# Delta-rule layer on eight cores: the sums of squares of k and q taken from the diagonals of small products on TensorE instead of from squares made on ScalarE

## The chip, the cores and the metric

One Trainium2 chip with its eight cores. Each core runs the same program on one of the eight sequences; nothing is exchanged. The time is that of the slowest core, in microseconds (us). Engines: PE is TensorE's matmul, PEld its weight load, DVE VectorE, ACT ScalarE, POOL GpSimd, SP the engine that issues the DMAs.

## The reference

Input x has 8 sequences of 256 tokens by 256 features. An attention-like layer with a gated delta rule (32 heads of 128 features) is followed by a feed-forward part, a layer norm, a second feed-forward part and another layer norm. The lines that matter here are those of k and q:

```python
q = _short_conv(h @ wq, conv_q)      # silu of a 4-tap convolution along the tokens
k = _short_conv(h @ wk, conv_k)
q = q * rsqrt(sum(q * q) + eps) * 128 ** -0.5     # per token and head, sum over 128 features
k = k * rsqrt(sum(k * k) + eps)
for each token:                      # per head, S is 128 x 128
    S = S * exp(g)
    S = S + beta * k * (v - k S)
    o = q S
```

The kernel does not loop over tokens. It works in chunks of 128 tokens, builds the triangular matrix of the products of the k of a chunk by seven levels of decay (half sizes 1, 2, 4, ... 64), inverts it level by level, and applies it to v. The lengths of k and q are never divided out of the large arrays: the sum of squares of k gives `gamma` (beta over the sum) and `rho`, and that of q gives `sq_eps`, which is used in the last norm of the output.

## The kernel before

Two heads of 256 tokens are one step, so there are 16 steps (`STEPS`) of `COLS` = 512 columns: `CH` = 4 chunks of 128 tokens, with the 128 features of a head on the partitions. The attention part is a software pipeline. `run_slots` calls `slot(t, ...)` on PE, ACT, DVE and POOL, each with an order written out by hand; there is no scheduler, and engines meet only by semaphores. In slot t, four steps are at work: the front (projection, convolution and silu of step t+1), the middle (sums, level 0 and first products of step t), the back (levels 1 to 6 and the inverse of step t-1), and the output (state and output product of steps t-2 and t-3). Three of the slots, the ones called `ahead`, also make the decays of the next four steps.

What one step does around the change, in the order in which it depends:

- ACT `silu(0, f)` writes `ksuf`, `silu(1, f)` writes `q_silu`; ACT `squares(f)` (L844 to L850) squares both into `prods`.
- PE `sums(m)` (L395 to L415): sixteen products of a 32-column block of `ksuf` with the same block of `q_silu` (L406; only the diagonals are used), and sixteen products of `prods` with a column of ones (L412), 64 tokens by 8 equal columns each. All go into PSUM bank `MB[1]`, and `sums_mm` tells it.
- DVE `norms(m)` (L1116 to L1134) reads them: `sk` and `sq_eps` (L1125, L1126), the diagonal of the q-k blocks by a mask into `low` (L1127), the reciprocal `rk` (L1130) and `gamma` (L1132), which sets `sums_ready`.
- Behind `norms` on DVE stand `level_kq(5, b)` (L1155; it scales `kq` by the decay totals once PE's level 5, L446, has been made), `turn_x(4, b)` (L1213), and then the convolution taps of q and v (L1108).
- PE after `sums(m)`: `inverse_p(4)` (L473), the q projection (L391), level 5 (L446), `inverse_xt(4)` (L515), the v projection (L391), level 6 (L451), `inverse_p(5)` (L478), the turn of v (L421), `inverse_x` (L495), and level 0 of the middle step (the L442 that follows). That last one writes the bank of the levels again, and so waits for ACT to have copied level 6.
- ACT meanwhile: last tap of q (L826), `copy_xt(4)` (L871), `copy_high(5)` (L905), `spread_x` (L857; it needs `turn_x(4)` of DVE), last tap of v (L826), `copy_high(6)` (L910).
- POOL meanwhile: level 5 of `ksuf` (L1391, released by the same L446), a product of totals (L1394), `first_q` (L1407: q times decay, 512 columns), and `first_x` (needs `gamma`).

Of the kernel before, what the change touches and what calls it, by code (L numbers as in the profile page):

```python
# [16 lines left out]
ALU = mybir.AluOpType  # L17
ACT = mybir.ActivationFunctionType
# [25 lines left out]
QK = 2 * CH * GAP  # L44
# [66 lines left out]
def attention(nc, ins, ctx, bank, x_sb, y_sb, ident, n2w, powers, onorm, ffn_w):  # L111
# [66 lines left out]
    ksuf = sb("ksuf", [P, 2, COLS])  # L178
    q_silu = sb("q_silu", [P, COLS])
    v_silu = sb("v_silu", [P, COLS])  # L180
    kq = sb("kq", [P, 4, 2, COLS])
    prods = sb("prods", [P, 2, COLS])
    totals = sb("totals", [P, COLS])
    sk = sb("sk", [P, CH])
    rk = sb("rk", [P, CH])
    gamma = sb("gamma", [P, 2, CH])
    rho = sb("rho", [P, CH])
    sq_eps = sb("sq_eps", [P, 4, CH])
# [28 lines left out]
    decay_ready, squares_ready = sem("decay_ready"), sem("squares_ready")  # L217
# [26 lines left out]
    def ab_view(l):  # L244
        n, i = (CH, HB) if l < LOW else (CH, BLK) if l == LOW else (CH // 2, HALF)
        return AB[:, 0:2 * n * i].rearrange("p (k n i) -> p k n i", k=2, n=n)

# [28 lines left out]
    with nc.Block() as block:  # L276
# [77 lines left out]
        def _(pe):  # L354
# [40 lines left out]
            def sums(s):  # L395

                if s == 0:
                    pe.wait_ge(low_copied, 2)
                    pe.wait_ge(beta_tanh, 1)
                    pe.wait_ge(const_set, 3)  # L400
                pe.wait_ge(squares_ready, s + 1)
                need(pe, y_added, 2 * (s - 2))
                for n in range(CH):
                    for b, rows in enumerate(blocks):
                        c = QK + n * BLK
                        pe.matmul(MB[1][rows, c:c + BLK], block_cols(ksuf[:, s % 2, :], n, b),  # L406
                                  block_cols(q_silu, n, b), start=True, stop=True)
# [378 lines left out]
        def _(act):  # L786
# [43 lines left out]
            def silu(i, s):  # L830

                act.wait_ge(conv_ready[i], s + 1)
                if i == 0:
                    need(act, k_turned, s - 1)
                if i == 1:
                    need(act, squares_ready, s)
                    need(act, sums_mm, s)
                    need(act, kq_init, s)
                if i == 2:
                    need(act, v_turned, s)  # L840
                dst = (ksuf[:, s % 2, :], q_silu[:, :], v_silu[:, :])[i]
                act.activation(dst, conv[:, i, :], ACT.Silu).then_inc(silu_ready[i], 1)  # L842

            def squares(s):  # L844

                act.wait_ge(silu_ready[0], s + 1)
                act.wait_ge(silu_ready[1], s + 1)
                need(act, sums_mm, s)
                act.activation(prods[:, 0, :], ksuf[:, s % 2, :], ACT.Square)
                act.activation(prods[:, 1, :], q_silu[:, :], ACT.Square).then_inc(squares_ready, 1)  # L850
# [114 lines left out]
            def slot(t, front, middle, back, outp, last, ahead):  # L965
# [59 lines left out]
                if front:  # L1025
                    silu(0, f)
                    squares(f)
# [31 lines left out]
            squares(0)  # L1059
# [10 lines left out]
            squares(1)  # L1070
# [4 lines left out]
        def _(dve):  # L1075
# [40 lines left out]
            def norms(s):  # L1116

                dve.wait_ge(sums_mm, s + 1)
                need(dve, rho_ready, s)
                need(dve, x_init, s)  # L1120
                need(dve, bt_full, s - 1)
                kk, qq = (MB[1][:, GAP * CH * a:GAP * CH * (a + 1)].rearrange("p (n g) -> p n g", g=GAP)[:, :, 0]
                          for a in range(2))
                qk = MB[1][:, QK:QK + CH * BLK].rearrange("p (n i) -> p n i", n=CH)
# [252 lines left out]
        def _(pool):  # L1377
# [24 lines left out]
            def first_q(s):  # L1402

                pool.wait_ge(decay_ready, s + 1)
                pool.wait_ge(silu_ready[1], s + 1)
                pool.wait_ge(k_init, s + 1)
                pool.tensor_tensor(kq[:, s % 4, 1, :], q_silu[:, :], decay_of(s), ALU.mult).then_inc(kq_init, 1)  # L1407
# [288 lines left out]
```

## Time and profile before

| | |
|---|---|
| median of 3 runs | 554.84 us (550.07 to 565.55) |
| profiled execution | 553.41 us |
| its span on the slowest core (core 6) | 551.6 us |
| spans of the eight cores | 540.9 to 551.6 us |
| mean granted TensorE clock, by core | 0.912 to 0.956 |

| engine, core 6 | busy | share of the span |
|---|---|---|
| PE | 494.4 us | 90% |
| PEld | 405.2 us | 73% |
| DVE | 385.8 us | 70% |
| ACT | 295.7 us | 54% |
| POOL | 233.7 us | 42% |

All rows are of core 6. Starts are in us from the start of the span. A float32 matmul of the code stands as two records in the trace, so sixteen matmuls are "x32". PE's ends are modelled and its groups overlap, so the price of a group on PE is best read from its start to the start of the next. "[0.34 <-ACT high L910]" at the end of a row is the idle time of the engine before it, and what ended that.

### The profile page before, as it was taken

The numbers are of one execution on the slowest core, as the hardware profiler recorded it, in microseconds if no ns is written. First come the engines' busy times: TensorE is split into PE (matmuls) and PEld (weight loads), VectorE is DVE, ScalarE is ACT, GpSimd is POOL, SyncE is SP. The second block draws the span as 40 slices with busy tenths as digits, with TensorE's granted clock in tenths as the row PEclk, the third lists the DMA queues.
The fourth block names the chain that finished last, engine by engine and source line by source line (L and its number), as shares of the span: only waits on it lengthen the run. The fifth ranks groups of instructions, "written<-read, shape, count | busy, mean of one in ns | idle before, by whom it ended". The sixth has DMA issues, their size and how long they took to land. (4 is left out here: it accounts for less than half of the span.)

```text
span 551.6 us, 26179 instructions; the slowest of 8 cores (540.9 to 551.6 us)
## 1 busy us (share of the span) xinstructions
PE 494.4 (90%) x11158; PEld 405.2 (73%) x11158; DVE 385.8 (70%) x1026; ACT 295.7 (54%) x751; POOL 233.7 (42%) x320
## 2 busy tenths in 40 slices
PE   6967999898989998999988989998998998889995
PEld 6755777677767866887877767877786877778883
DVE  1877669897868798778886988886789655133324
ACT  3733556974637569556564787564556442521010
POOL 3053354455464644555645445546365563110000
PEclk9978789999999999799999999999799988898887
DMA  7983011121212111212120211121100000000000
GB/s 213 301 260 102 6 48 41 31 71 32 72 29 87 48 39 31 71 32 71 32 88 25 61 31 60 33 61 32 60 14 22 24 2 4 2 1 1 0 1 19
DMA packets 23395, 29.79 MB, mean 54 GB/s; under 512 B 4656, under 2 KB 15856, under 8 KB 23280
## 3 DMA queue, kind: packets, MB, share of 16 engines
q1 hardware_dynamic: 23280, 28.11, 17.1%
q8 instruction: 89, 1.46, 1.1%
q14 instruction: 26, 0.21, 0.1%
HBM read 27.84 MB, written 0.26 MB: 51 GB/s over the span
## 5 line engine op out<-in xcount | busy, mean ns | idle before, releaser
L1391 POOL TENSOR_TENSOR ksuf<-ksuf,totals 128x256 f32<-128x256 f32 x96 | 68.5, 713 | 168.7 <-PE bank L442 93.4
L1108 DVE SCALAR_TENSOR_TENSOR conv<-bank,conv_all,conv 128x253 f32<-128x253 f32 (+2 forms) x288 | 124.7, 474 | 8.5 <-issue 0.4
L391 PE MATMUL bank<-hT,w_qkv 128*128 128x256 f32 x384 | 101.4, 411 | 0.0
L391 PEld LDWEIGHTS bank<-hT,w_qkv 128*128 128x128 f32 x384 | 73.7, 202 | 11.1
L1155 DVE TENSOR_TENSOR kq<-kq,totals 128x512 f32<-128x512 f32 x96 | 71.2, 742 | 15.2 <-PE bank L446 15.0
L826 ACT ACTIVATE conv<-bank,conv_all 128x256 f32<-128x256 f32 x96 | 40.0, 470 | 39.7 <-PE bank L391 39.2
L442 PE MATMUL bank<-kq,ksuf 128*32 128x32 f32 x2560 | 38.5, 200 | 8.4 <-ACT high L910 4.7
L871 ACT ACTIVATE X_low<-bank 128x64 f32<-128x64 f32 x64 | 14.3, 224 | 58.1 <-PE bank L515 56.3
L515 PE MATMUL bank<-X_low,IP_low 32*32 32x16 f32 x2048 | 30.6, 181 | 12.6 <-issue 7.6
L442 PEld LDWEIGHTS bank<-kq,ksuf 128*32 128x32 f32 x2560 | 29.4, 112 | 16.1 <-issue 13.2
L92 PE MATMUL bank<-ident 128*128 128x128 f32 x178 | 31.4, 325 | 8.1 <-DMA ident<-in_identity 3.8
L1391 POOL TENSOR_TENSOR ksuf<-ksuf,decay 128x256 f32<-128x256 f32 x16 | 19.6, 1228 | 44.2 <-DVE kq L1155 41.8
L515 PEld LDWEIGHTS bank<-X_low,IP_low 32*32 32x32 f32 x2048 | 24.3, 108 | 18.7 <-issue 13.0
L1174 DVE COPY_PREDICATED low<-masks_low,bank 128x128 f32<-128x128 int32 x80 | 27.6, 345 | 14.1 <-PE bank L442 13.9
L1394 POOL TENSOR_TENSOR totals<-totals 128x128 f32<-128x128 f32 (+4 forms) x80 | 36.3, 453 | 0.0
L473 PE MATMUL bank<-X_low,low 32*32 32x16 f32 x2048 | 29.8, 183 | 6.8 <-DVE X_low L1213 5.1
L615 PE MATMUL bank<-w_on,z_T 128*128 128x256 f32 x128 | 34.5, 392 | 1.5 <-issue 1.5
L473 PEld LDWEIGHTS bank<-X_low,low 32*32 32x32 f32 x2048 | 23.6, 110 | 16.0 <-issue 12.5
L92 PEld LDWEIGHTS bank<-ident 128*128 128x128 f32 x178 | 27.5, 229 | 10.4 <-DMA ident<-in_identity 3.8
L1223 DVE SCALAR_TENSOR_TENSOR y_sb<-bank,f_norm,y_sb 128x256 f32<-128x256 f32 x64 | 27.9, 478 | 7.6 <-PE bank L615 6.1
L1213 DVE STREAM_TRANSPOSE X_low<-X_low 128x128 f32<-128x128 f32 x64 | 19.7, 307 | 14.1 <-ACT X_low L871 13.6
L1400 POOL TENSOR_TENSOR kq<-ksuf,decay 128x512 f32<-128x512 f32 x16 | 20.4, 1272 | 19.6 <-ACT ksuf L842 19.6
(162 smaller groups left out, 1028.1 us busy)
## 6 DMA issues: line engine op xcount, KB each, us to landing
w_qkv<-in_w_qkv SPq DMA_DIRECT2D x48, 256.0 KB, 3.7
w_o<-in_wo SPq DMA_DIRECT2D x16, 256.0 KB, 2.7
w<-in_w SPq DMA_DIRECT2D x3, 1024.0 KB, 11.0
g_b<-in_g_b SPq DMA_DIRECT2D x16, 128.0 KB, 2.2
f_b<-in_f_b SPq DMA_DIRECT2D x13, 128.0 KB, 3.6
gate_T<-in_gate SPq DMA_DIRECT2D x1, 704.0 KB, 12.2
up_T<-in_up SPq DMA_DIRECT2D x1, 704.0 KB, 10.8
down_T<-in_down SPq DMA_DIRECT2D x1, 640.0 KB, 10.9
```

Of the source, the lines that this page charges most:

```text
L92: pe.matmul(into[:, 0:P], ident[:, :], ident[:, :], start=True, stop=True)
L391: mm = pe.matmul(projected(i, s)[:, e * S:(e + 1) * S], w_qkv[:, s % 2, i, k, e * HD:(e + 1) * HD], hT[:, k, :], start=(k == 0), stop=(k = ...
L442: mm = pe.matmul(ab_view(l)[c:c + BLK, :, n, :], block_cols(ksuf[:, s % 2, :], n, c // BLK), halves_of_two(kq[:, j, :, n * P + c:n * P + c ...
L473: mm = pe.matmul(PB[rows, n * HB:(n + 1) * HB], low[rows, l, n * BLK:(n + 1) * BLK], halves(X_low[rows, s % 2, 0, n * BLK:(n + 1) * BLK], ...
L515: mm = pe.matmul(XTB[rows, n * HB:(n + 1) * HB], IP_low[rows, l - 1, n * BLK:(n + 1) * BLK], halves(X_low[rows, s % 2, 1, n * BLK:(n + 1) ...
L615: mm = pe.matmul(MB[1][:, n * D:(n + 1) * D], z_T[:, chunk(2 * i + n)], w_on[:, i, :], start=True, stop=True)
L826: op = act.activation(conv[:, i, e * S:(e + 1) * S], projected(i, s)[:, e * S:(e + 1) * S], ACT.Copy, scale=conv_all[:, i, head, TAPS - 1: ...
L1108: op = dve.scalar_tensor_tensor(out=acc, in0=projected(i, s)[:, e * S:(e + 1) * S - back], scalar=conv_all[:, i, head, TAPS - 1 - back:TAP ...
L1155: dve.tensor_tensor(view, view, tot.unsqueeze(1).unsqueeze(3).to_broadcast([P, 2, r, m]), ALU.mult).then_inc(kq_up, 1)
L1223: op = dve.scalar_tensor_tensor(out=y, in0=MB[1][:, n * D:(n + 1) * D], scalar=f_norm[:, 2 * i + n:2 * i + n + 1], in1=y, op0=ALU.mult, op ...
L1391: pool.tensor_tensor(view, view, right.unsqueeze(2).to_broadcast([P, right.shape[1], m]), ALU.mult).then_inc(ks_up, 1)
L1394: pool.tensor_tensor(total(s, l + 1), tot[:, :, 0], tot[:, :, 1], ALU.mult).then_inc(total_up, 1)
```

## The change

ACT's `squares` is gone, and with it `prods` and the semaphore `squares_ready`. `ksuf` and `q_silu` now lie in one tile `ksuf_q`, so that one matmul can read a block of both as its moving operand, and `q_silu` has two buffers. PE's sixteen k-q products now move 2 x 32 columns (k and q against k), and sixteen products of 32 columns (q against q) take the place of the sixteen with the ones. DVE's `norms` takes the diagonals of all three by a mask: one operation over 8 x 32 columns for the squares (with eps added, so the sum over the diagonal has eps in it once), the old one for the q-k blocks, then a sum over each block of 32. `silu(1, s)` waits for the sums and the q product of two steps before, not one.

```diff
-                pe.wait_ge(squares_ready, s + 1)
+                pe.wait_ge(silu_ready[0], s + 1)
+                pe.wait_ge(silu_ready[1], s + 1)
...
-                        c = QK + n * BLK
-                        pe.matmul(MB[1][rows, c:c + BLK], block_cols(ksuf[:, s % 2, :], n, b),
-                                  block_cols(q_silu, n, b), start=True, stop=True)
+                        pe.matmul(diagonals()[rows, 1:3, n, :], block_cols(ksuf[:, s % 2, :], n, b),
+                                  ksuf_q[:, :, s % 2, n * P + b * BLK:n * P + (b + 1) * BLK], start=True, stop=True)
                 for n in range(CH):
-                    for a in range(2):
-                        for r in (0, HALF):
-                            c = GAP * (CH * a + n)
-                            mm = pe.matmul(MB[1][r:r + HALF, c:c + GAP], prods[:, a, n * P + r:n * P + r + HALF], ones[:, :],
-                                           start=True, stop=True)
+                    for b, rows in enumerate(blocks):
+                        mm = pe.matmul(diagonals()[rows, 0, n, :], block_cols(q_silu[:, s % 2, :], n, b),
+                                       block_cols(q_silu[:, s % 2, :], n, b), start=True, stop=True)
...
-            def squares(s):
-
-                act.wait_ge(silu_ready[0], s + 1)
-                act.wait_ge(silu_ready[1], s + 1)
-                need(act, sums_mm, s)
-                act.activation(prods[:, 0, :], ksuf[:, s % 2, :], ACT.Square)
-                act.activation(prods[:, 1, :], q_silu[:, :], ACT.Square).then_inc(squares_ready, 1)
...
-                dve.tensor_scalar(sk[:, :], kk, EPS, None, ALU.add)
-                dve.tensor_scalar(sq_eps[:, s % 4, :], qq, EPS, 4 * HD * EPS, ALU.add, ALU.mult)
-                dve.tensor_tensor(low[:, LOW + s % 2, :].rearrange("p (n i) -> p n i", n=CH), qk,
-                                  eye_blocks[:, :].unsqueeze(1).to_broadcast([P, CH, BLK]), ALU.mult).then_inc(bt_init, 1)
+                eye = eye_blocks[:, :].unsqueeze(1).to_broadcast([P, CH, BLK])
+                eyes = eye_blocks[:, :].unsqueeze(1).to_broadcast([P, 2 * CH, BLK])
+                dve.scalar_tensor_tensor(out=squares[:, :, :], in0=MB[1][:, 0:2 * CH * BLK].rearrange("p (r i) -> p r i", i=BLK),
+                                         scalar=EPS, in1=eyes, op0=ALU.add, op1=ALU.mult)
+                dve.tensor_tensor(low[:, LOW + s % 2, :].rearrange("p (n i) -> p n i", n=CH), diagonals()[:, 2, :, :], eye,
+                                  ALU.mult).then_inc(bt_init, 1)
                 dve.drain()
+                dve.tensor_reduce(sums_eps[:, :], squares[:, :, :], mybir.AxisListType.X, ALU.add)
+                dve.drain()
+                dve.tensor_scalar(sq_eps[:, s % 4, :], sums_eps[:, 0:CH], 4 * HD * EPS, None, ALU.mult)
                 dve.reciprocal(rk[:, :], sk[:, :])
```

On DVE, in the first full slot (the same in all that follow), the end of the k taps (`conv`), `norms`, and what stands behind it; before:

```order
L1182 SCALAR_TENSOR_TENSOR IP_low<-bank,eye_low 128x4x16
L1125 TENSOR_SCALAR sk<-bank 128x4
L1126 TENSOR_SCALAR sq_eps<-bank 128x4
L1127 TENSOR_TENSOR low<-bank,eye_blocks 128x128
L1130 RECIPROCAL rk<-sk 128x4
L1132 TENSOR_TENSOR gamma<-rk,beta_all 128x4
L1155 TENSOR_TENSOR kq<-kq,totals 128x16x32
L1213 STREAM_TRANSPOSE X_low<-X_low 128x128
```

and after:

```order
L1174 SCALAR_TENSOR_TENSOR IP_low<-bank,eye_low 128x4x16
L1114 SCALAR_TENSOR_TENSOR squares<-bank,eye_blocks 128x256
L1116 TENSOR_TENSOR low<-bank,eye_blocks 128x128
L1119 TENSOR_REDUCE sums_eps<-squares 128x8
L1121 TENSOR_SCALAR sq_eps<-sums_eps 128x4
L1122 RECIPROCAL rk<-sums_eps 128x4
L1124 TENSOR_TENSOR gamma<-rk,beta_all 128x4
L1147 TENSOR_TENSOR kq<-kq,totals 128x16x32
L1205 STREAM_TRANSPOSE X_low<-X_low 128x128
```

Nothing moved; one operation of 4 columns went, and one of 256 columns and a sum over 256 columns came ahead of `gamma` and `kq`. The same place of the slot on PE, from the output products (L591, L593) to the sums, before:

```order
L591 MATMUL bank<-high,u_tok 128x128 x2
L593 MATMUL bank<-kq,state 128x128
L406 MATMUL bank<-q_silu,ksuf 32x32 x16
L412 MATMUL bank<-ones,prods 64x8 x16
```

and after:

```order
L593 MATMUL bank<-high,u_tok 128x128 x2
L595 MATMUL bank<-kq,state 128x128
L410 MATMUL bank<-ksuf_q 32x2x32 x16
L414 MATMUL bank<-ksuf_q 32x32 x16
```

The number of matmuls is the same, 32; their shapes are others.

## Rows read from the trace of the kernel before

**Rows 1.** Page, part 1: busy time and share by engine
```profile
PE 494.4 (90%) x11158; PEld 405.2 (73%) x11158; DVE 385.8 (70%) x1026; ACT 295.7 (54%) x751; POOL 233.7 (42%) x320
```

**Rows 2.** Windows, two slots: length; PE, PEld, DVE, ACT, POOL busy; clock; DMA
```profile
166.47:190.72 24.25, 23.78 (x672) 19.59 (x671) 20.86 (x57) 15.22 (x42) 12.75 (x18) 1.00 0.22 64
223.07:250.73 27.66, 26.48 (x671) 21.73 (x670) 20.61 (x57) 15.17 (x41) 14.19 (x20) 0.90 0.17 51
```

**Rows 3.** Timeline of PE, slot of 166.47: start, us, instruction, idle before
```profile
166.47 0.46 PE L406 MATMUL bank<-q_silu,ksuf 128*32 128x32 f32 x32
166.86 1.10 PE L412 MATMUL bank<-ones,prods 128*64 128x8 f32 x32
167.89 0.44 PE L473 MATMUL bank<-X_low,low 32*32 32x16 f32 x32
...
170.18 0.64 PE L446 MATMUL bank<-kq,ksuf 128*32 128x64 f32 x16
170.76 0.44 PE L515 MATMUL bank<-X_low,IP_low 32*32 32x16 f32 x32
...
175.51 0.46 PE L442 MATMUL bank<-kq,ksuf 128*32 128x32 f32 x32 [0.34 <-ACT high L910]
```

**Rows 4.** Timeline of DVE, the same slot
```profile
169.98 0.15 DVE L1125 TENSOR_SCALAR sk<-bank 128x4 f32<-128x4 f32 x1
...
170.12 0.28 DVE L1127 TENSOR_TENSOR low<-bank,eye_blocks 128x128 f32<-128x128 f32 x1
170.49 0.18 DVE L1130 RECIPROCAL rk<-sk 128x4 f32<-128x4 f32 x1
170.75 0.17 DVE L1132 TENSOR_TENSOR gamma<-rk,beta_all 128x4 f32<-128x4 f32 x1
170.87 0.69 DVE L1155 TENSOR_TENSOR kq<-kq,totals 128x512 f32<-128x512 f32 x1
171.53 0.31 DVE L1213 STREAM_TRANSPOSE X_low<-X_low 128x128 f32<-128x128 f32 x1
```

**Rows 5.** Timeline of ACT, the same slot
```profile
171.39 0.74 ACT L905 ACTIVATE high<-bank 32x256 f32<-32x256 f32 x2
172.16 1.69 ACT L857 ACTIVATE X<-X_low 32x256 f32<-32x256 f32 x4
...
174.61 0.76 ACT L910 ACTIVATE high<-bank 64x256 f32<-64x256 f32 x2
```

**Rows 6.** Timeline of PE, slot of 223.07, at a low granted clock
```profile
223.07 0.66 PE L406 MATMUL bank<-q_silu,ksuf 128*32 128x32 f32 x32
223.65 1.88 PE L412 MATMUL bank<-ones,prods 128*64 128x8 f32 x32
225.47 0.62 PE L473 MATMUL bank<-X_low,low 32*32 32x16 f32 x32
```

**Rows 7.** Groups by shape: count, busy us, mean ns, idle before
```profile
L1621 DVE SCALAR_TENSOR_TENSOR f_t<-f_th,bank 128x256 f32<-128x256 f32 x13 | 5.5, 421 | 27.5 <-ACT f_th L1587 27.5
L1230 DVE TENSOR_TENSOR r<-r_tok,bank 128x256 f32<-128x256 f32 x16 | 6.5, 409 | 0.0
L850 ACT ACTIVATE prods<-q_silu 128x512 f32<-128x512 f32 x16 | 9.8, 613 | 0.0
```

**Rows 8.** Timeline of POOL: the slot of 166.47, then later in it
```profile
170.92 1.12 POOL L1391 TENSOR_TENSOR ksuf<-ksuf,totals 128x256 f32<-128x256 f32 x1 [5.10 <-PE bank L446]
...
172.17 1.27 POOL L1407 TENSOR_TENSOR kq<-q_silu,decay 128x512 f32<-128x512 f32 x1
...
186.11 0.64 POOL L1391 TENSOR_TENSOR ksuf<-ksuf,totals 128x256 f32<-128x256 f32 x1 [1.71 <-PE bank L442]
```

**Rows 9.** Timeline of DVE at that later place
```profile
186.14 1.15 DVE L1155 TENSOR_TENSOR kq<-kq,totals 128x512 f32<-128x512 f32 x1
```

**Rows 10.** Waits: who waited for whom; us in total, times, longest
```profile
DVE kq L1155 <- PE bank L446: 15.0, 13, 3.4
```

**Rows 11.** Timeline of PE, the first sums of the kernel
```profile
30.32 0.46 PE L406 MATMUL bank<-q_silu,ksuf 128*32 128x32 f32 x32 [0.69 <-ACT prods L850]
```

More of the change, by code:

```diff
@@ L43 @@
 GAP = 8
-QK = 2 * CH * GAP
 FFN_LOADS = 12
@@ L177, in attention @@
     conv = sb("conv", [P, 3, COLS])
-    ksuf = sb("ksuf", [P, 2, COLS])
-    q_silu = sb("q_silu", [P, COLS])
+    ksuf_q = sb("ksuf_q", [P, 2, 2, COLS])
+    ksuf, q_silu = ksuf_q[:, 0, :, :], ksuf_q[:, 1, :, :]
     v_silu = sb("v_silu", [P, COLS])
     kq = sb("kq", [P, 4, 2, COLS])
-    prods = sb("prods", [P, 2, COLS])
     totals = sb("totals", [P, COLS])
-    sk = sb("sk", [P, CH])
+    sums_eps = sb("sums_eps", [P, 2 * CH])
+    sk = sums_eps[:, CH:2 * CH]
     rk = sb("rk", [P, CH])
@@ L187, in attention @@
     rho = sb("rho", [P, CH])
+    squares = sb("squares", [P, 2 * CH, BLK])
     sq_eps = sb("sq_eps", [P, 4, CH])
@@ L216, in attention @@
     silu_ready = [sem(f"{x}_silu") for x in "kqv"]
-    decay_ready, squares_ready = sem("decay_ready"), sem("squares_ready")
+    decay_ready = sem("decay_ready")
     sums_mm, sums_ready, rho_ready = sem("sums_mm"), sem("sums_ready"), sem("rho_ready")
@@ L246, in ab_view, with diagonals @@
         return AB[:, 0:2 * n * i].rearrange("p (k n i) -> p k n i", k=2, n=n)
+    def diagonals():
+        return MB[1][:, 0:3 * CH * BLK].rearrange("p (k n i) -> p k n i", k=3, n=CH)
     blocks = [slice(b * BLK, (b + 1) * BLK) for b in range(P // BLK)]
@@ L835, in silu @@
                 if i == 1:
-                    need(act, squares_ready, s)
-                    need(act, sums_mm, s)
-                    need(act, kq_init, s)
+                    need(act, sums_mm, s - 1)
+                    need(act, kq_init, s - 1)
                 if i == 2:
                     need(act, v_turned, s)
-                dst = (ksuf[:, s % 2, :], q_silu[:, :], v_silu[:, :])[i]
+                dst = (ksuf[:, s % 2, :], q_silu[:, s % 2, :], v_silu[:, :])[i]
                 act.activation(dst, conv[:, i, :], ACT.Silu).then_inc(silu_ready[i], 1)
-            def squares(s):
-                act.wait_ge(silu_ready[0], s + 1)
-                act.wait_ge(silu_ready[1], s + 1)
-                need(act, sums_mm, s)
-                act.activation(prods[:, 0, :], ksuf[:, s % 2, :], ACT.Square)
-                act.activation(prods[:, 1, :], q_silu[:, :], ACT.Square).then_inc(squares_ready, 1)
             def spread_x(s):
@@ L1026, in slot @@
                     silu(0, f)
-                    squares(f)
                 if middle:
@@ L1058, in _ @@
             silu(1, 0)
-            squares(0)
             act.wait_ge(const_in, 16 * CONSTANTS)
@@ L1069, in _ @@
             copy_xt(2, 0)
-            squares(1)
             copy_xt(3, 0)
@@ L1121, in norms @@
                 need(dve, bt_full, s - 1)
-                kk, qq = (MB[1][:, GAP * CH * a:GAP * CH * (a + 1)].rearrange("p (n g) -> p n g", g=GAP)[:, :, 0]
-                          for a in range(2))
-                qk = MB[1][:, QK:QK + CH * BLK].rearrange("p (n i) -> p n i", n=CH)
-                dve.tensor_scalar(sk[:, :], kk, EPS, None, ALU.add)
-                dve.tensor_scalar(sq_eps[:, s % 4, :], qq, EPS, 4 * HD * EPS, ALU.add, ALU.mult)
-                dve.tensor_tensor(low[:, LOW + s % 2, :].rearrange("p (n i) -> p n i", n=CH), qk,
-                                  eye_blocks[:, :].unsqueeze(1).to_broadcast([P, CH, BLK]), ALU.mult).then_inc(bt_init, 1)
+                eye = eye_blocks[:, :].unsqueeze(1).to_broadcast([P, CH, BLK])
[4 more added lines that the diff above has]
+                                  ALU.mult).then_inc(bt_init, 1)
                 dve.drain()
+                dve.tensor_reduce(sums_eps[:, :], squares[:, :, :], mybir.AxisListType.X, ALU.add)
+                dve.drain()
+                dve.tensor_scalar(sq_eps[:, s % 4, :], sums_eps[:, 0:CH], 4 * HD * EPS, None, ALU.mult)
                 dve.reciprocal(rk[:, :], sk[:, :])
@@ L1406, in first_q @@
                 pool.wait_ge(k_init, s + 1)
-                pool.tensor_tensor(kq[:, s % 4, 1, :], q_silu[:, :], decay_of(s), ALU.mult).then_inc(kq_init, 1)
+                pool.tensor_tensor(kq[:, s % 4, 1, :], q_silu[:, s % 2, :], decay_of(s), ALU.mult).then_inc(kq_init, 1)
             def output_norms(s):
```

## The prediction

> **What bounds the kernel now.** The page's busy shares come first: PE 90%, DVE 70%, ACT 54% [rows 1]. So PE sets the pace, and 1.2 us less on ACT is by itself worth nothing. Then the windows, one per slot: a slot with the clock fully granted takes 24.25 us, of which PE is busy 23.78; one with a mean granted clock of 0.90 takes 27.66 [rows 2]. Then the timelines of the four engines over the stretch from the sums (L406) to level 0 (L442). I call their starts T = 166.47 and p0 = 175.51 [rows 3]. The reader is to see that two chains run side by side here and meet on ACT:
>
> - PE's: sums, `inverse_p(4)`, projection, level 5 (L446). ACT copies it (L905), then `spread_x` (L857) starts at 172.16, one after the other without a gap; copying v's last tap and level 6 (L910) ends at 175.37, and PE's p0, which has idled 0.34 us for it, follows [rows 3, 5].
> - DVE's: `norms` from 169.98, `kq` of level 5 at 170.87, `turn_x(4)` at 171.53, ended 171.84 [rows 4]. `spread_x` needs this too, and it is ready 0.32 us before ACT is (172.16 - 171.84).
>
> So in the best slots DVE has 0.32 us to spare on the way to p0, and PE has none.
>
> **PE's part.** From start to start, the k-q products take 0.39 us and those with the ones 1.03: 1.42 together [rows 3]. New are sixteen products of 2 x 32 moving columns and sixteen of 32. The second kind is the old L406: 0.39. For the first there are two bounds. Below: as the same sixteen with half the columns, 0.39. Above: level 5 makes eight products of 64 columns in 0.58 [rows 3], on two column groups; sixteen one behind the other would be 1.16. But the new ones go round four groups, which should run beside each other as those of L406 do, so I take 0.58. New sum 0.97, **saved 0.45 us** per step (bounds 0.64 saved, 0.13 lost). At the low clock the old pair takes 2.40 (0.58 + 1.82) [rows 6]; with 0.58 + 2 x 0.58 for the new one, 0.66 is saved.
>
> The Trainium skill ("TensorEngine Tiling (Array Packing)", Instruction Overhead) says that a matmul has a fixed overhead of some 60 cycles, so that one column costs as much as sixty. By that rule the widening from 32 to 64 is nearly free and the lower bound holds: 0.64 saved instead of 0.45, 3 us more over sixteen steps if PE alone decided.
>
> **DVE's part.** Old: from the start of `norms` (169.98) to `kq` (170.87), 0.89 us [rows 4]. New, start to start: the masked squares, 256 columns out of PSUM, 0.42 as L1621 [rows 7], of which 0.34 pass before the next starts (a 0.15 us operation without a drain behind it lets the next start after 0.07); the q-k diagonal and drain 0.37 [rows 4]; the sum over 256 columns of SBUF: the trace has no such operation; nearest is L1230, 256 columns, 0.41 [rows 7], plus 0.09 of drain, 0.50 (bounds: 0.28 as L1127's 128 columns, 0.6); `sq_eps` 0.07; the reciprocal and drain 0.26, `gamma` 0.12 [rows 4]. Sum 1.66: **added 0.77 us** (0.55 to 0.9). Queued behind it: `kq` and `turn_x(4)`, for which PE's level 6, its `inverse_p(5)`, and ACT's `spread_x` wait, then the taps. That is more than the 0.32 to spare.
>
> **The collision.** POOL starts level 5 of `ksuf` when L446 is done, at 170.92, and its q product (1.27 us, L1407) at 172.17 [rows 8]. Before, DVE's `kq` went 0.05 us ahead of it. What happens otherwise is shown at 186.11: POOL had started first, and DVE's `kq`, 0.69 alone, took 1.15 (0.64 - 0.03 is POOL's remainder) [rows 8, 9]; and when DVE is first, POOL's 0.64 becomes 1.12 [rows 8]. These operations, with two operands in SBUF, run one after the other, whole. `gamma` (two small SBUF operands) should be held in the same way. The Trainium skill ("GPSIMD Engine Reference", Specifications) says the same: GpSimd shares its SBUF interfaces with VectorE, and contends with VectorE instructions of two SBUF inputs. The trace agrees, by 1.15 against 0.69.
>
> Now the slot of 166.47 again, after the change. POOL's level 5 starts 0.45 earlier, 170.47; alone it takes 0.64, the totals 0.16, so the q product runs 171.24 to 172.51. `gamma` is ready at 169.98 + 1.54 = 171.52, in the middle of it. It waits till about 172.5, `kq` runs to 173.3, `turn_x(4)` to 173.6: `spread_x` starts at 173.6 instead of 172.16, and p0 comes **1.44 us later**. Without the collision it would be 171.84 + 0.77 = 172.61, 0.45 later. Either way PE's saving turns into a longer wait at level 6 and p0.
>
> This holds where L446 is early. Where PE is held up between T and L446, `kq` waited for it: 13 times, 15.0 us, the longest 3.4 [rows 10]. The long ones are slots at the low clock, three on this core. The rest average about half a microsecond. With such a wait of over about 0.4 us, POOL's q product starts after `gamma` (171.24 + 0.4 - 171.52 is over zero), `kq` gets in ahead of it, and the two chains come out about even with before. Of the eleven slots at full clock I take six as collisions.
>
> **The sum**, against the profiled execution (553.4 us; 1.4 below the median shown, 554.8):
> - six slots x 1.44: +8.6
> - five slots about even: +0.5
> - three slots at the low clock, where PE's saving is kept: 3 x 0.66 = -2.0
> - the first sums, where PE idles 0.69 for the squares [rows 11]; the longer `norms` takes its part back: -0.3
> - the clock: each collision gives PE over 1.5 us more of idle time between stretches of small products. Before, the slot of 223.07 at a mean clock of 0.90 cost 3.4 us over the other [rows 2]. I add one such stretch: +3.4 (bounds 0 and four, 13.6).
>
> Together +10.2: 563.6, I say **564 us**, 1.7% above the median shown.
>
> ACT's 2 x 0.61 us [rows 7] are free: behind the squares stand a copy and a tap that wait for PE anyway. The wider buffers and the looser waits of `silu(1)` cost nothing; nothing waited there. If that cover were missing it would be a gain, at most the 0.69 at the start.
>
> **Rivals.**
> 1. PE decides (faster). If the sum over 256 columns is cheap, `gamma` gets ahead of POOL's q product, and DVE's slack grows through PE's own short holds, the saving is kept: 16 x 0.45 to 0.64 and 0.7 at the start, 8 to 11 us: 543 to 546. It needs `norms` to grow by less than its 0.32 of slack less the saving, so it is hardly open in slots like that of 166.47 [rows 3, 4]; only held-up slots speak for it.
> 2. Late DVE without collision. `gamma` on four columns slips between POOL's operations. Then +0.45 in six slots, 0 in five, -2.3 for the rest: 2.7 - 2.3, so 554.
> 3. Every full-clock slot collides and the clock falls often (slower). If the time that PE loses to its own holds moves elsewhere, L446 is early in all eleven slots: 11 x 1.44 = 15.8, less 2.3, and two low stretches 6.8: +20, 574. The Trainium skill ("TensorE: Matmul & The Clock Gate", The HAM clock gate) has the clock gated by how busy PE has been; by that rule more idle time means more stretches at half clock, which is this case. What speaks against it: the row of waits shows that L446 is often late.
> 4. Nothing on PE is saved, as the wide products take the upper bound (1.16): L446 0.13 later, the q product from 171.82, after `gamma`. Then DVE's 0.77 less 0.32 is what is left, +0.45 in six slots and 0.13 in the rest: 557.
>
> **The numbers.** My forecast, half the slots colliding (557 to 571), has 0.42; rival 1 0.12, rival 2 0.13, rival 3 0.23, rival 4 0.10. Over 2% above 554.8 is above 566: all of rival 3 and somewhat under half of the forecast, 0.42. Over 2% below, under 544, is about half of rival 1 and little else: 0.08. Within 2%, which is about what a measurement of this kernel can tell from no change: 0.50. The range of 8 in 10 leaves out half of rival 1 and the far part of rival 3: 547 to 578.
>
> **What would show it.** In the profile after: the sums pair from start to start 0.97 us on PE (0.78 by the rule of the skill); the time from the first operation of `norms` to `kq` 1.66 us where nothing holds it and about 2.6 where POOL's q product runs; `gamma` or `kq` with a stretched duration beside that product; PE idle before level 6 and before p0, released by DVE and ACT; p0 10.5 us after T, against 9.04 [rows 3]. The forecast falls if `kq` still waits for L446 in most slots, if `gamma` takes 0.17 beside a running POOL product, or if the slots get shorter at the same clock.

## Result, and the profile after

| | before | after |
|---|---|---|
| median of the runs of one call | 556.54 us (550.07 to 565.55) | 573.21 us (571.16 to 578.21) |
| ratio | 1 | 1.033, interval 1.021 to 1.044 |
| profiled execution | 553.4 us | 571.2 us, span 569.3 |
| mean granted clock over the span, cores 0 to 7 | 0.912 to 0.956 | 0.889 to 0.944 |

The kernel became 3.3% slower, 16.7 us by the medians, where the forecast was 1.7%. Whatever the kernel, some executions have cores at a lower granted clock for longer; the ratios leave these out, and of the traces only that of e1 is of such an execution.

The page of the kernel after, parts 1 and 5, slowest core (core 3); the first line answers to [rows 1]:

```profile
PE 506.9 (89%) x11158; PEld 409.6 (72%) x11158; DVE 410.6 (72%) x1042; ACT 278.7 (49%) x719; POOL 232.8 (41%) x320
...
L1147 DVE TENSOR_TENSOR kq<-kq,totals 128x512 f32<-128x512 f32 x96 | 72.5, 755 | 2.5 <-PE bank L448 1.9
...
L850 ACT ACTIVATE X<-X_low 32x256 f32<-32x256 f32 x64 | 26.5, 414 | 15.4 <-DVE X_low L1205 14.8
```

ACT is relieved by 17 us and DVE loaded by 25. PE is busy for 12.5 us more, but that compares two different cores: the slowest was core 6 before and is core 3 now, which was granted 0.81 of the clock in much of its first 180 us. On core 6, PE is busy for 486.4 us now against 494.4. The page alone doesn't show what the clock did; the middle of the run, below, does. `kq` of DVE, which had waited 15.0 us for level 5 of PE [rows 10], now waits 1.9: DVE is the late one. `spread_x` (L850 now, L857 before) waits 14.8 us for `turn_x`.

Timeline of PE after, core 3, from the sums (T = 403.83) to level 0 (p0 = 414.26), and the projection behind it; it answers to [rows 3]:

```profile
403.83 0.65 PE L410 MATMUL bank<-ksuf_q 128*32 128x64 f32 x32
404.30 0.48 PE L414 MATMUL bank<-ksuf_q 128*32 128x32 f32 x32
404.71 0.44 PE L475 MATMUL bank<-X_low,low 32*32 32x16 f32 x32
405.37 1.99 PE L395 MATMUL bank<-hT,w_qkv 128*128 128x256 f32 x8 [0.22 <-ACT gate_th L919]
407.30 0.64 PE L448 MATMUL bank<-kq,ksuf_q 128*32 128x64 f32 x16
...
410.71 0.66 PE L453 MATMUL bank<-kq,ksuf_q 128*32 128x128 f32 x16 [0.48 <-DVE kq L1147]
...
413.78 0.43 PE L497 MATMUL bank<-minus_P,X_low 32*32 32x32 f32 x8 [1.45 <-DVE minus_P L1179]
414.26 0.46 PE L444 MATMUL bank<-kq,ksuf_q 128*32 128x32 f32 x32
...
416.84 0.67 PE L528 MATMUL bank<-X,Pm_last 128*32 128x64 f32 x16
417.44 3.01 PE L395 MATMUL bank<-hT,w_qkv 128*128 128x256 f32 x8
```

The two kinds of sums take 0.88 us from start to start (403.83 to 404.71) instead of 1.42. Then PE waits 0.48 us for `kq` and 1.45 us for `minus_P`, the step `one_minus_p(5)` of DVE, and p0 is at T + 10.43. Eight products of a projection took 1.99 us ahead of these waits and 3.01 behind them. The same step before, in the slot of [rows 3], on DVE and on PE:

```profile
174.40 0.28 DVE L1187 TENSOR_SCALAR minus_P<-bank 128x128 f32<-128x128 f32 x1
```

```profile
174.74 0.43 PE L495 MATMUL bank<-minus_P,X_low 32*32 32x32 f32 x8
```

There `minus_P` ended at 174.68, 0.06 us ahead of `inverse_x`: DVE had next to nothing to spare at this step.

Timelines of DVE and of POOL in the same stretch; they answer to [rows 4] and [rows 8]:

```profile
407.35 0.42 DVE L1114 SCALAR_TENSOR_TENSOR squares<-bank,eye_blocks 128x256 f32<-128x256 f32 x1
407.68 0.28 DVE L1116 TENSOR_TENSOR low<-bank,eye_blocks 128x128 f32<-128x128 f32 x1
408.06 0.42 DVE L1119 TENSOR_REDUCE sums_eps<-squares 128x8 f32<-128x256 f32 x1
408.55 0.17 DVE L1121 TENSOR_SCALAR sq_eps<-sums_eps 128x4 f32<-128x4 f32 x1
408.63 0.17 DVE L1122 RECIPROCAL rk<-sums_eps 128x4 f32<-128x4 f32 x1
408.87 1.18 DVE L1124 TENSOR_TENSOR gamma<-rk,beta_all 128x4 f32<-128x4 f32 x1
409.98 0.68 DVE L1147 TENSOR_TENSOR kq<-kq,totals 128x512 f32<-128x512 f32 x1
410.58 0.30 DVE L1205 STREAM_TRANSPOSE X_low<-X_low 128x128 f32<-128x128 f32 x1
```

```profile
408.03 0.62 POOL L1383 TENSOR_TENSOR ksuf_q<-ksuf_q,totals 128x256 f32<-128x256 f32 x1 [3.51 <-PE bank L448]
408.61 0.20 POOL L1386 TENSOR_TENSOR totals<-totals 128x8 f32<-128x8 f32 x1
408.77 1.27 POOL L1399 TENSOR_TENSOR kq<-ksuf_q,decay 128x512 f32<-128x512 f32 x1
```

`gamma`, 0.17 us before [rows 4], lasts 1.18: it starts 0.10 us after POOL's q product and ends with it (410.05 and 410.04). This is the forecast collision. It is seen (`gamma` over 1 us) in 7 to 9 of the fourteen slots in the middle of the run on each of the eight cores, 9 on this one. Most of the others aren't free either: there POOL's level 5 holds `gamma` for 0.3 to 0.6 us, or `kq` takes about 1.1.

Windows of the same slot, ahead of p0 and behind it, columns as in [rows 2]:

```profile
403.83:414.26 10.43, 8.23 (x205) 6.33 (x205) 9.78 (x25) 6.24 (x17) 4.85 (x7) 1.00 0.28 78
414.26:431.16 16.90, 16.83 (x467) 13.61 (x467) 12.91 (x34) 7.91 (x24) 8.49 (x12) 0.90 0.04 12
```

and the same two stretches before, in the slot of [rows 3]:

```profile
166.47:175.51 9.04, 8.63 (x205) 6.89 (x205) 8.41 (x24) 6.21 (x17) 4.25 (x6) 1.00 0.39 120
175.51:190.72 15.21, 15.16 (x467) 12.70 (x467) 12.46 (x34) 9.01 (x26) 8.51 (x12) 1.00 0.12 31
```

The first part lost 1.39 us: PE idles 1.79 longer (2.20 against 0.41) and is busy 0.40 less. The second has the same 467 products and next to no idle time either, and lost 1.69 at a mean clock of 0.90: a stretch at the lower level, 1.2 GHz, follows p0. So of 3.08 us in this slot more than half is the clock. (The slot of [rows 3] is the shortest of before, so 3.08 is more than a slot lost on average.)

Counted in the granted clock between 80 and 430 us, over the eight cores, there are 3.8 stretches at half clock per core before (17.5 us) and 8.9 after (34.8 us). Where they begin says more than their number: of the 65 that begin in this time after the change, 52 begin between T + 9.8 and T + 12.6, around p0 and behind the two waits; of the 23 before, none does.

From the sums of step 2 to those of step 15, thirteen slots, the mean core takes 375.7 us instead of 358.3, 17.4 more; ahead of them and behind them nothing is lost. In these slots PE idles 13.8 us more, the shorter sums give back 13 x 0.54 = 7.0, and 21.9 us more pass at half clock, which cost at most half of that, 10.9. Together these make 17.7.

### The profile page after: what moved, and what is told of

It reads as the page before. It is cut to its first block and busy times, and to the rows that moved or that the text cites. A ratio compares the mean times of both kernels' runs of the same rounds, so it can differ in the third digit from the quotient of the medians.

```text
span 569.3 us, 26149 instructions; the slowest of 8 cores (557.6 to 569.3 us)
## 1 busy us (share of the span) xinstructions
PE 506.9 (89%) x11158; PEld 409.6 (72%) x11158; DVE 410.6 (72%) x1042; ACT 278.7 (49%) x719; POOL 232.8 (41%) x320
## 5 line engine op out<-in xcount | busy, mean ns | idle before, releaser
L1383 POOL TENSOR_TENSOR ksuf_q<-ksuf_q,totals 128x256 f32<-128x256 f32 x96 | 63.2, 658 | 180.7 <-PE bank L444 109.6
L395 PE MATMUL bank<-hT,w_qkv 128*128 128x256 f32 x384 | 107.5, 429 | 0.8 <-ACT gate_th L919 0.4
L395 PEld LDWEIGHTS bank<-hT,w_qkv 128*128 128x128 f32 x384 | 77.1, 211 | 14.4 <-issue 1.4
L1147 DVE TENSOR_TENSOR kq<-kq,totals 128x512 f32<-128x512 f32 x96 | 72.5, 755 | 2.5 <-PE bank L448 1.9
L444 PE MATMUL bank<-kq,ksuf_q 128*32 128x32 f32 x2560 | 39.7, 204 | 3.7 <-POOL ksuf_q L1383 1.5
L1383 POOL TENSOR_TENSOR ksuf_q<-ksuf_q,decay 128x256 f32<-128x256 f32 x16 | 19.6, 1225 | 54.7 <-DVE kq L1147 51.8
L444 PEld LDWEIGHTS bank<-kq,ksuf_q 128*32 128x32 f32 x2560 | 30.5, 116 | 12.2 <-issue 5.2
L617 PE MATMUL bank<-w_on,z_T 128*128 128x256 f32 x128 | 36.4, 410 | 0.0
L475 PEld LDWEIGHTS bank<-X_low,low 32*32 32x32 f32 x2048 | 23.8, 111 | 16.6 <-issue 12.1
L850 ACT ACTIVATE X<-X_low 32x256 f32<-32x256 f32 x64 | 26.5, 414 | 15.4 <-DVE X_low L1205 14.8
L1174 DVE SCALAR_TENSOR_TENSOR IP_low<-bank,eye_low 128x64 f32<-128x64 f32 x64 | 14.1, 220 | 21.3 <-PE bank L475 21.0
## 6 DMA issues: line engine op xcount, KB each, us to landing
up_T<-in_up SPq DMA_DIRECT2D x1, 704.0 KB, 11.8
down_T<-in_down SPq DMA_DIRECT2D x1, 640.0 KB, 12.6
```

The lines of the kernel that those rows point to most:

```text
L395: mm = pe.matmul(projected(i, s)[:, e * S:(e + 1) * S], w_qkv[:, s % 2, i, k, e * HD:(e + 1) * HD], hT[:, k, :], start=(k == 0), stop=(k = ...
L444: mm = pe.matmul(ab_view(l)[c:c + BLK, :, n, :], block_cols(ksuf[:, s % 2, :], n, c // BLK), halves_of_two(kq[:, j, :, n * P + c:n * P + c ...
L475: mm = pe.matmul(PB[rows, n * HB:(n + 1) * HB], low[rows, l, n * BLK:(n + 1) * BLK], halves(X_low[rows, s % 2, 0, n * BLK:(n + 1) * BLK], ...
L617: mm = pe.matmul(MB[1][:, n * D:(n + 1) * D], z_T[:, chunk(2 * i + n)], w_on[:, i, :], start=True, stop=True)
L1147: dve.tensor_tensor(view, view, tot.unsqueeze(1).unsqueeze(3).to_broadcast([P, 2, r, m]), ALU.mult).then_inc(kq_up, 1)
L1383: pool.tensor_tensor(view, view, right.unsqueeze(2).to_broadcast([P, right.shape[1], m]), ALU.mult).then_inc(ks_up, 1)
```

## Experiments

Their diffs are against the kernel named. Ratios are to the kernel before, run in the same call, with the interval; kernels of one call (e1 to e4, e5 to e8, e9 to e11) shared a chip. "Half clock" is stretches per core, and us, between 80 and 430 us, each from one profiled execution. "Clock" is the mean granted clock of all cores over the executions behind the ratio, and next to it that of the kernel before in the same call; for "after" that of before is not on record.

| run | ratio | interval | half clock | clock, and of before |
|---|---|---|---|---|
| after | 1.033 | 1.021 to 1.044 | 8.9, 34.8 | 0.921 |
| e1_gamma_first | 1.021 | 1.016 to 1.026 | 6.8, 25.2 | 0.943, 0.953 |
| e2_short_norms | 0.995 | 0.990 to 1.000 | 4.8, 16.6 | 0.961, 0.953 |
| e3_fill_idle | 1.020 | 1.013 to 1.026 | 3.1, 9.5 | 0.963, 0.953 |
| e4_long_norms_before | 1.037 | 1.029 to 1.044 | 7.5, 35.9 | 0.929, 0.953 |
| e5_q_early | 1.006 | 1.000 to 1.013 | 6.6, 24.7 | 0.947, 0.946 |
| e6_q_early_fill | 0.994 | 0.989 to 0.999 | 3.6, 14.9 | 0.957, 0.946 |
| e7_squares_kept | 1.039 | 1.019 to 1.058 | 11.8, 45.5 | 0.927, 0.946 |
| e8_before_fill | 1.008 | 1.003 to 1.013 | 4.9, 26.0 | 0.943, 0.946 |
| e9_before_q_early | 1.006 | 1.002 to 1.010 | 4.6, 22.8 | 0.945, 0.948 |
| e10_short_norms_q_early | 0.990 | 0.985 to 0.995 | 4.1, 13.3 | 0.957, 0.948 |
| e11_norms_late | 1.054 | 1.045 to 1.063 | 13.8, 53.6 | 0.916, 0.948 |

**e1: take the q product out of `gamma`'s way on POOL.** Against after:

```diff
-                    first_q(b)
                     first_x(b)
+                    first_q(b)
```

> The changed kernel, with one thing moved: on POOL, first_x (which waits for gamma) stands ahead of first_q, the product of q and decay of 1.27 us, so that this product can't begin before gamma has been made. The work on every engine is the same. My theory (gamma and the kq behind it are held by that long POOL product, which an earlier L446 lets in first): gamma takes 0.16 us again in every slot instead of up to 1.22, kq of level 5 begins about 5.2 us after the sums, level 0 begins 9.5 us after them in slots where PE isn't held up (10.4 in the changed kernel), there are fewer stretches at half clock, about 4 per core in the middle of the kernel instead of 8, and the time is 0 to 4 us over the kernel before: a ratio of 1.00 to 1.01. The rival (the longer norms on DVE by itself, its 0.77 us in each of sixteen steps, is what costs, whoever it meets): 1.025 to 1.035, as the changed kernel.

Timeline of DVE, then of POOL, in the slot with T = 309.35:

```profile
314.39 0.16 DVE L1124 TENSOR_TENSOR gamma<-rk,beta_all 128x4 f32<-128x4 f32 x1
314.49 0.69 DVE L1147 TENSOR_TENSOR kq<-kq,totals 128x512 f32<-128x512 f32 x1
```

```profile
314.63 0.81 POOL L1423 TENSOR_TENSOR X_low<-eye_blocks,gamma 128x128 f32<-128x128 f32 x1 [0.30 <-DVE gamma L1124]
315.41 1.27 POOL L1399 TENSOR_TENSOR kq<-ksuf_q,decay 128x512 f32<-128x512 f32 x1
```

`gamma` is back at 0.16 us and p0 at T + 9.45 in such slots, as expected, and in no slot does it take over 0.62 us; so the long stretch of `gamma` was POOL's q product. The time, 1.021, missed both the 1.00 to 1.01 expected and the rival's 1.025 to 1.035: 6.8 half-clock stretches per core are left where four were expected, and 27 of the 49 that begin in the middle of the run still begin behind the wait at p0.

**e2: PE's change without DVE's longer `norms`.** Against after; the sums of squares are left out, one column of each block stands for them:

```diff
-                dve.scalar_tensor_tensor(out=squares[...], in0=diagonals()[:, 0:2, ...], ... ALU.mult)
...
-                dve.tensor_reduce(sums_eps[...], squares[...], mybir.AxisListType.X, ALU.add)
+                dve.tensor_scalar(sk[:, :], diagonals()[:, 1, :, 0], 1.0, None, ALU.max)
+                dve.tensor_scalar(sq_eps[:, s % 4, :], diagonals()[:, 0, :, 0], 1.0, 4 * HD * EPS, ALU.max, ALU.mult)
```

> The changed kernel with the old number and sizes of operations in norms: sk and sq_eps are taken from the first column of each 32-column block, bounded below by 1, instead of from the masked diagonal and its sum. So the sums of squares are left out of the computation; PE's and ACT's part of the change stays. My theory: gamma begins 4.28 us after the sums and stays ahead of the long POOL product, but it meets POOL's level 5, which now starts at 4.2 and takes 0.62, so kq begins at about 4.9 and the earlier L446 brings little: level 0 begins about 9.1 after the sums in free slots (9.04 before). Time 549 to 557 where before is 556, ratio 0.985 to 1.00. The rival (PE alone decides, as its 90% of the span suggest): 16 times 0.54 us less, level 0 at 8.5, ratio 0.98 or less.

Timeline of DVE, slot with T = 299.97:

```profile
303.99 0.18 DVE L1118 RECIPROCAL rk<-sums_eps 128x4 f32<-128x4 f32 x1
304.25 0.56 DVE L1120 TENSOR_TENSOR gamma<-rk,beta_all 128x4 f32<-128x4 f32 x1
304.73 0.68 DVE L1143 TENSOR_TENSOR kq<-kq,totals 128x512 f32<-128x512 f32 x1
```

As expected, 0.995: with DVE's old `norms` the change costs nothing, its wider buffers and looser waits included. `gamma` meets the end of POOL's level 5 (0.56 us), p0 is at T + 9.05 to 9.06 in the slots that run free. That also says that PE's 0.54 us per slot is kept only in part: p0 stands where it stood, at T + 9.04 [rows 3]. The 16.7 us are DVE's 0.77 us per slot and what follows from it.

**e3: PE kept busy in its two new waits.** Against after:

```diff
+                if front and back:
+                    keep_warm(pe, 2, XB, ident)
                 if back:
                     pairs_level(6, b)
...
                 if middle:
                     turn_v(m)
+                if front and back:
+                    keep_warm(pe, 4, XB, ident)
```

> The changed kernel, with products that nobody reads put on PE where it now waits: two of 128 x 128 ahead of level 6 and four ahead of inverse_x, in all full slots. It gives PE more work and nothing else. My theory (a part of the loss, about half, is the clock: each stretch of idle time ahead of level 6 and of inverse_x is followed by one at half clock): the stretches at half clock fall from about 8 per core to about 4 in the middle of the kernel, and the time falls by 4 to 10 us against the changed kernel, ratio 1.01 to 1.025 against before. The rival (the clock follows from something else and the loss is the waiting itself): as many stretches as in the changed kernel and a ratio of 1.03 to 1.04.

Window from 80 to 430 us on core 6, of before, after and this kernel:

```profile
80.00:430.00 350.00, 323.38 (x8481) 261.98 (x8483) 285.12 (x761) 222.79 (x567) 178.88 (x241) 0.98 0.16 47
```

```profile
80.00:430.00 350.00, 314.59 (x8153) 251.33 (x8152) 290.38 (x736) 200.92 (x519) 170.44 (x231) 0.95 0.17 46
```

```profile
80.00:430.00 350.00, 321.35 (x8413) 264.46 (x8406) 294.17 (x747) 203.63 (x526) 171.77 (x233) 0.99 0.17 47
```

The collision stays (`gamma` over 1 us in 9 to 12 of fourteen slots per core, p0 at T + 10.43 and later), the clock goes from 0.95 to 0.99, the half-clock stretches from 8.9 to 3.1 per core, and none of those left begins between T + 9.8 and T + 12.6. So it is the idle time in these two waits that brings the stretches behind p0. Its price is less sure from this run alone: 1.020 against 1.033 is 1.3%, but the two intervals overlap, and the added products aren't free. e5 and e6, run in one call, price it better.

**e4: DVE's longer `norms` alone, in the kernel before.** The new operations run beside the old ones, and their result isn't used. PE and ACT are as before:

```diff
+                dve.scalar_tensor_tensor(out=squares_all[...], in0=MB[1][...], scalar=EPS, in1=eyes, ALU.add, ALU.mult)
                 dve.tensor_tensor(low...)
                 dve.drain()
+                dve.tensor_reduce(spare[:, :], squares_all[:, :, :], mybir.AxisListType.X, ALU.add)
+                dve.tensor_scalar(sk...)
+                dve.tensor_scalar(sq_eps...)
```

> The kernel before, with DVE's part of the change alone: the masked operation over 256 columns and the sum over them are made in norms and not used; 0.84 us more on DVE, PE and ACT as before. My theory: gamma is ready 5.1 us after the sums, when POOL's level 5 (from 4.45) ends, and it and kq get in ahead of the long product, as that can start only at 5.3: kq at about 5.4 and level 0 0.65 later in free slots, even in held ones. Time 4 to 8 us over before, ratio 1.007 to 1.015, and clearly less than the changed kernel, although PE's saving isn't in it. The rival (the longer norms alone): at least as slow as the changed kernel, 1.03 to 1.045, since PE's saving is missing.

A miss: 1.037, as slow as the whole change, and where the rival had it. Timelines of DVE and POOL, slot with T = 405.94:

```profile
411.04 0.16 DVE L1139 TENSOR_TENSOR gamma<-rk,beta_all 128x4 f32<-128x4 f32 x1
411.15 1.79 DVE L1162 TENSOR_TENSOR kq<-kq,totals 128x512 f32<-128x512 f32 x1
412.86 0.30 DVE L1220 STREAM_TRANSPOSE X_low<-X_low 128x128 f32<-128x128 f32 x1
```

```profile
410.97 0.20 POOL L1401 TENSOR_TENSOR totals<-totals 128x8 f32<-128x8 f32 x1
411.13 1.26 POOL L1414 TENSOR_TENSOR kq<-q_silu,decay 128x512 f32<-128x512 f32 x1
```

I had expected no collision here, since PE is no earlier. But here `kq` itself comes 0.02 us after POOL's q product and takes 1.79 us instead of 0.69. It does so in four slots of this core (5, 10, 11, 13, counted from 0), with p0 at T + 10.6. In two others (6, 8) `kq` is the first by 0.1 us, POOL's product takes 1.72 instead, and p0 is at T + 9.5. Over the eight cores, `kq` takes over 1 us in 42 of 112 slots. So about a tenth of a microsecond in the order decides 1.1 us, and the collision needs only DVE's longer `norms`, not PE's saving.

**e5: q product out of the way altogether**, ahead of POOL's level 5, when its inputs have long been there. Against after:

```diff
                 if back:
                     first_k(b)
+                    first_q(b)
                 if outp:
                     level(5, o)
                 if back:
-                    first_q(b)
                     first_x(b)
```

> The changed kernel, with POOL's long product (q times decay) put right behind first_k and ahead of level 5 of ksuf, where POOL used to idle about 4 us; all work is as in the changed kernel. It is the other way to keep gamma clear of that product, and level 6 and rho on POOL come earlier by it as well. Theory, as it stands after the first four runs (three parts: the collision, the longer norms, and the stretches at half clock that both bring): as e1, gamma 0.16 to 0.5 us, level 0 at 9.4 to 9.7 us after the sums in free slots, ratio 1.010 to 1.025. If the order of POOL's work had done something else in e1 (such as first_x coming earlier), this one keeps the loss of the changed kernel, 1.03.

1.006 against 1.033: this order takes back 2.6%, more than was expected (1.010 to 1.025). Timeline of PE, slot with T = 308.18:

```profile
314.51 0.66 PE L453 MATMUL bank<-kq,ksuf_q 128*32 128x128 f32 x16
...
317.13 0.43 PE L497 MATMUL bank<-minus_P,X_low 32*32 32x32 f32 x8 [1.01 <-DVE minus_P L1179]
317.62 0.46 PE L444 MATMUL bank<-kq,ksuf_q 128*32 128x32 f32 x32
```

p0 is at T + 9.44, but PE still idles 1.01 us for `minus_P`, and 6.6 half-clock stretches per core are left. e1 and e5 both clear `gamma` of the long product, yet e1's ratio took back only 1.2%. About half of that gap is in what the ratios divide by: in the executions that the ratios use, e1 took 560.5 us and e5 556.7 (medians), while the kernel before took 548.2 in e1's call and 554.0 in e5's. So the collision's price is 1.2% to 2.6%, and not better known.

**e6: e5 with PE kept busy**, `keep_warm` 1 before level 6 and 3 before `inverse_x`, at the places of e3.

> e5 and products that nobody reads on PE: one of 128 x 128 ahead of level 6 and three ahead of inverse_x. Theory of three parts: with the collision gone and the clock held up, only the 0.45 us per slot of the longer norms are left, less the sums' 0.5 us where PE decides: ratio 0.995 to 1.010, with 2 to 4 stretches at half clock per core in the middle. If collision and clock are one cause told twice (the clock falling only after a collision), it is as e5.

0.994, interval 0.989 to 0.999, with 3.6 stretches, none of them beginning between T + 9.8 and T + 12.6, where 27 of e5's 49 begin: within 1% of before, and just below the range expected. Against e5 in the same call it is 1.3% faster (1.006 to 0.994, the intervals don't overlap), with the collision gone in both: this is the price of the lower clock that the remaining idle time brings, less what the added products cost. So collision and clock are not one cause told twice.

**e7: ACT's squares put back** into after, unused (`act.activation(prods..., ACT.Square)` twice per step).

> The changed kernel with ACT's two squares put back in their old place, their results unused and nobody waiting for them. Theory: ACT's 1.2 us per step are worth nothing, ratio as in the changed kernel, 1.025 to 1.04. The rival (ACT's relief gave something back): 5 us or more slower than the changed kernel, 1.04 or more.

1.039 (1.019 to 1.058) against 1.033 (1.021 to 1.044): no difference that can be measured, to within some 2%. Nothing speaks against the forecast that ACT's 1.2 us per step is free.

**e8 and e9: what the two remedies do to the kernel before.** e8 has one `keep_warm` before `inverse_x`, e9 the order of e5.

> The kernel before with one product of 128 x 128 that nobody reads ahead of inverse_x in all full slots. It is the control for e3 and e6: does such work help without the change too? Theory: PE idles there only some 0.4 us and the clock falls in about 3 stretches per core anyway, so it gains nothing: ratio 0.995 to 1.005, 2 to 4 stretches. If it gains over 1%, the fills of e3 and e6 show nothing of the change.

> The kernel before, with POOL's product of q and decay moved ahead of its level 5 of ksuf, as in e5, and nothing else. It is the control for e5: what is that order worth without the change? Theory: before, gamma and kq never met that product, so nothing is gained: ratio 0.995 to 1.005. If it gains over 1%, what e5 took back isn't the collision that the change brought.

1.008 and 1.006, both slightly slower and both just above their expectation; e8's clock is no higher than that of before (0.943 and 0.946). Neither is a gain of its own, so what the two remedies take back in e3 to e6 is what the change had brought. e8's filling is smaller than that of e3 (two and four products) and e6 (one and three); more of it was not tried in the kernel before.

**e10: e2 with the order of e5.** The sums of squares are left out as in e2.

> e2 (the changed kernel with norms as short as before, the sums of squares left out) with POOL's product early as in e5. It prices PE's part of the change with the smallest norms and no long POOL product behind them. Theory: what is left on DVE's side, z, the k taps, one_minus_p and norms, ends only 4.4 us after the sums, and gamma and kq still meet POOL's level 5 (0.62 us from 4.2 on): level 0 at 9.05 in free slots, so PE's 0.54 us per step come through only in held slots: ratio 0.985 to 0.998. The rival that PE's saving was all there to be had: 0.98 or less.

0.990 (0.985 to 0.995), as expected. This is the most that PE's and ACT's saving brings when DVE pays nothing: 5 us, not the 8.6 of 16 x 0.54.

**e11: `norms` behind the urgent work.** e5, with `level_kq(5)` and `turn_x(4)` ahead of `norms`:

```diff
-                if middle:
-                    norms(m)
                 if back:
                     level_kq(5, b)
                     turn_x(4, b)
+                if middle:
+                    norms(m)
```

> e5 with norms moved behind kq of level 5 and turn_x(4) on DVE, so that neither level 6 nor spread_x waits for it. Theory: the 0.77 us are still ahead of one_minus_p(5), for which PE's inverse_x waits right before level 0; kq begins at 4.2 after the sums and spread_x at 5.2, but the taps of q are 1.2 us later than in e5, so inverse_x comes at 9.6 and level 0 at 10.1 instead of 9.45: ratio 1.01 to 1.03. The rival (only what stands ahead of kq counts): level 0 at 8.6 to 9.0 and a ratio under 1.00.

1.054, slower than after itself and than the 1.03 that was the upper end expected; the place of the loss was right. Waits of this kernel, then of after (us in total, times, longest):

```profile
PE bank L497 <- DVE minus_P L1179: 24.1, 15, 2.0
```

```profile
PE bank L497 <- DVE minus_P L1179: 13.3, 13, 1.6
```

`kq` and `turn_x` were as early as wanted, and it didn't help: `minus_P` comes behind `norms` and six taps in any order, and `kq` now waits for level 5 while DVE has nothing else to do. With p0 at T + 10.0 to 11.0 and 13.8 half-clock stretches per core, 75 of 104 beginning between T + 9.8 and T + 12.6, it is also the plainest case of idle PE and low clock together.

## Why the prediction was right or wrong

The time, 573.2 us, lies in the range (547 to 578), but it is 9.2 us above the forecast: the loss was nearly twice the one forecast, and the time lies where rival 3 put it (574). The chances leaned to "within 2%" (0.50), and slower by over 2% (0.42) is what happened.

- **PE's pair of sums.** It was 0.97 us forecast, 0.88 measured in free slots; 0.54 saved instead of 0.45. The rule of the Trainium skill ("TensorEngine Tiling (Array Packing)", Instruction Overhead) gave 0.78. The widened kind takes 0.47 from start to start, between its bound of 0.39 and the 0.58 that I took: the second half of the columns is not free, but cheap.
- **DVE's `norms`.** From its first operation to `kq` 1.66 us forecast. Where nothing holds it, e5 (T = 308.18) shows `kq` at T + 5.14 and the first operation at T + 3.52, 1.62. The reduction over 256 columns takes 0.42, as the nearest row of before [rows 7] had it.
- **The collision.** Right in place and size: `gamma` ready at T + 5.04 (5.05 was worked out), held until the q product ends, p0 at T + 10.43 (10.5). Without it p0 is at T + 9.44 (9.49) in e1 and e5. Six slots were forecast; 7 to 9 of fourteen show it, and the five "about even" were not even, as POOL's level 5 held `gamma` or `kq` in most of them. e1 and e5 confirm the cause. That PE's earlier level 5 was needed for it is refuted by e4.
- **The slack of DVE.** "0.32 us to spare" was read at `spread_x` alone. DVE's later step `minus_P`, for which `inverse_x` waits, had 0.06 us: in after, e5 and e11 it ends the wait. The sum came out right, since in the collision both paths end within 0.2 us (ACT's L903 and L497), but this path was overlooked, and by it all that DVE's work ahead of `minus_P` grows counts.
- **The clock**, the step that failed by its size. The sum had +3.4 us, one more stretch at a low clock. In the thirteen slots above, 21.9 us more pass at half clock, which cost up to 10.9. The other terms had +6.8, and what was measured for them is idle time less the shorter sums, 13.8 - 7.0, also 6.8; that these agree is partly luck, as more slots were held than forecast and by a second wait that was overlooked. The loss by the medians, 16.7 us, is 6.5 above the 10.2 of the sum, and this term lacked up to 7.5. Its bound (four stretches, 13.6) held, its likeliest value did not: the forecast priced the fall of the clock as rare, though each collision leaves PE idle for 0.48 and 1.45 us ahead of p0, and 52 of 65 stretches begin right there. e6 against e5 shows 1.3%, about 7 us, for the part of it that is left without the collision. The Trainium skill ("TensorE: Matmul & The Clock Gate", The HAM clock gate) ties the clock to how busy PE has been, and rival 3 followed it; the traces agree, by a mean clock of 0.95 with the idle time and 0.99 with it filled on core 6.
- **ACT's squares.** No cost was measurable (e7), as forecast.
- **Rivals.** Rival 1 fell: `gamma` didn't get ahead, and DVE wasn't shorter; even with short `norms` the gain is 0.5 to 1.0% (e2, e10). Rival 2 is what e5 measures: 1.006, 558 us on the 554.8 shown, against 554 forecast. Rival 3 was right that the clock falls often, but had 6.8 us for it, not up to 10.9, and had every slot collide; that its sum meets the time is partly luck. Rival 4 fell by the 0.88 us.

What stays open: how the 16.7 us split exactly between collision and clock, as the collision brings some of the idle time that the clock follows (e5 also lowers the number of stretches, from 8.9 to 6.6), and why e8 and e9, without DVE's longer work, have more half-clock time than before in their profiled execution; over all their executions the mean clock is the same within 0.003.

## What to carry to other kernels

Before work is moved from one engine to another, list every later step for which the bounding engine waits on the receiving one, not only the next; here the engine that got the work had 0.32 us to spare at one step and 0.06 at the step behind it. Where two engines run operations with two operands in SBUF within a tenth of a microsecond of each other, ask what puts them in order, and move the one that isn't urgent to where its inputs have long been there (2.6% here by e5, for two lines). And on TensorE, price idle gaps of one or two microseconds that come back in every slot together with the slow stretches that can follow them.

## What was not expected of the hardware

An operation of DVE on four columns can be held for a whole operation of POOL: `gamma` took 1.18 us instead of 0.16. It holds without exception in the kernel after: of its 128 `gamma` on eight cores, 97 begin while a POOL operation with two operands in SBUF is running (67 beside L1399, 30 beside L1383), and each of these ends 0.02 us behind it; the 31 that begin with POOL idle aren't stretched. The order is decided by some hundredths of a microsecond (e4: 0.02 us late cost `kq` 1.1 us). It isn't only operations with two tensors: `sq_eps`, a `tensor_scalar` on four columns, was stretched beside POOL's level 5 (L1383). Timeline of DVE after, slot with T = 174.87:

```profile
179.09 0.42 DVE L1119 TENSOR_REDUCE sums_eps<-squares 128x8 f32<-128x256 f32 x1
179.59 0.39 DVE L1121 TENSOR_SCALAR sq_eps<-sums_eps 128x4 f32<-128x4 f32 x1
179.89 0.17 DVE L1122 RECIPROCAL rk<-sums_eps 128x4 f32<-128x4 f32 x1
180.13 1.22 DVE L1124 TENSOR_TENSOR gamma<-rk,beta_all 128x4 f32<-128x4 f32 x1
```

There 0.17 became 0.39, while POOL's level 5 (from 179.33, 0.62 us) ended at 179.95. It is no single case: 48 of the 128 are stretched to over 0.25 us, each began while POOL's level 5 (or its q product) was running, and each ends 0.02 to 0.03 us behind it. The sum over 256 columns ahead of it (L1119) isn't held: all 128 take 0.42 us, that of the slot of 403.83 beside level 5 too.
